# Blocks of 1024 queries in an additive-attention kernel: key parts added on VectorE and GpSimd, one tanh over four units

## The edit

The diagonal key blocks are handled in blocks of 1024 queries (`WIDE`, with h the half); the blocks of earlier keys keep 2048 (h is None). For the diagonal ones VectorE adds the key part to the query part for three of the four units of a round and GpSimd for the fourth, written into the tanh slot; then one activation takes the tanh of all four units in place. All four units of a round start at the same query. The two tanh slots of 2048 become four places of 1024, and the pairs of score banks alternate between blocks. The exponential, the context and both sums work on a half block of up to 1024 queries, with two buffers in place of three. The exponential drops the bias b2, and the epsilon of the denominator is scaled by exp(-b2) instead. The first attention blocks may start when a quarter of the row maxima of the first batch is done. The projections of the queries, the keys and the convolutions are issued as column tiles of 32, the keys' with a smaller weight. The costs that the scheduler counts with are changed too, so the order of the stages is another throughout.

```diff
+WIDE = 1024
...
-NEB = 3
+NEB = 2
+VUNITS = 3
...
+    def lo(self, g=0):
+        return max(self.base, BLK * self.rel + 8 * g)
+
+    def ts(self, g=0):
+        return list(range(self.lo(g) // CHUNK, self.end // CHUNK))
+
+    def part(self, h):
+        return max(self.lo(), WIDE * h), WIDE * h + WIDE
+
+    def bank(self, t):
+        return 2 * self.pair[t // 2] + t % 2
+
+    def diag(self):
+        return self.rel >= 0 and BLK * self.rel >= self.base
...
+            kinds = [(jb, None) for jb in range(SBLK * s)]
+            kinds += [(jb, 0) for jb in range(SBLK * s, SBLK * s + SBLK // 2)]
+            kinds += [(jb, 1) for jb in range(SBLK * s, SBLK * s + SBLK)]
+            for jb, h in kinds:
+                x = Block(len(out), b, s, jb, h)
+                if h is None:
+                    x.pair = {0: 0, 1: 1}
+                elif (b, s, h) == (0, 0, 0):
+                    x.pair = {0: 0}
+                else:
+                    x.pair, turn = {h: turn}, 1 - turn
+                for k in x.hs:
+                    x.earlier[k] = latest.get(x.pair[k])
+                    latest[x.pair[k]] = (x.n, k)
+                    x.before[k] = done.get(k)
+                    x.opens[k] = x.before[k] is None or (out[x.before[k]].b, out[x.before[k]].s) != (b, s)
+                    done[k] = x.n
...
+def all_rounds(blocks):
+    out, at, used = [], 0, {}
+    for x in blocks:
+        for g in range(4):
+            R = Round(len(out), x, g)
+            R.slot, R.side = at // 2, at % 2
+            for i in range(2 if x.h is None else 1):
+                q = (at + i) % 4
+                if q in used and used[q] not in R.before:
+                    R.before.append(used[q])
+                used[q] = R.r
+            at = (at + (2 if x.h is None else 1)) % 4
...
+        def add_keys(eng, R, units):
+
+            x, c = R.x, R.cols()
+            for k in units:
+                kg = 16 * x.jb + 4 * k + R.g
+                yield eng(S[:, UNITS * R.slot + k, c], F[:, SUP * x.s + x.lo(R.g):SUP * x.s + x.end], keypart(x.b, kg, kg + 1))
+
+        def scores(x, h):
+
+            lo, hi = x.part(h)
+            return PS[:, 2 * x.pair[h]:2 * x.pair[h] + 2, :].rearrange("p a b -> p (a b)")[:, lo - WIDE * h:hi - WIDE * h]
+
+        def exps(x, h):
...
+            def A(r):
+                R = rounds[r]
+                slots_free(pool, R)
+                inputs_ready(pool, R.x)
+                for last in add_keys(lambda y, z, key: pool.tensor_scalar(y, z, 1.0, key, ALU.mult, ALU.add), R, range(VUNITS, UNITS)):
+                    pass
+                last.then_inc(s_ap, 1)
...
-            def T(R, k):
-                blk, g = blocks[R // 4], R % 4
-                if k == 0 and R >= 2:
-                    act.wait_ge(s_tr, at["tr", (R - 2, PER - 1)])
-                if blk.first and g == 0 and k == 0:
-
-                    act.wait_ge(s_wf, at["wf", ("L5", blk.b, PER * blk.s + PER - 1)])
-                q = blk.start(k, g)
-                kg = 16 * blk.jb + 4 * k + g
-                nc.scalar.activation(S[:, 4 * (R % 2) + k, q:SUP], F[:, SUP * blk.s + q:SUP * blk.s + SUP], ACT.Tanh,
-                                     bias=keypart(blk.b, kg, kg + 1)).then_inc(s_th, 1)
-
-            def E(n, t):
-                blk, e = blocks[n], o.es[n, t]
-                off = blk.off(t)
-                act.wait_ge(s_tr, at["tr", (4 * n + 3, t)])
+            nc.scalar.activation(EPS[:, 0:1], pk("b2"), ACT.Exp, scale=-1.0).then_inc(s_eps, 1)
+
+            def T(r, k):
+                R = rounds[r]
+                x, c = R.x, R.cols()
+                if x.h is None:
+                    if k == 0:
+                        slots_free(act, R)
+                        inputs_ready(act, x)
+                    kg = 16 * x.jb + 4 * k + R.g
+                    nc.scalar.activation(S[:, UNITS * R.slot + k, :], F[:, SUP * x.s:SUP * x.s + SUP], ACT.Tanh,
+                                         bias=keypart(x.b, kg, kg + 1)).then_inc(s_th, 1)
+                else:
+                    act.wait_ge(s_av, at["av", r])
+                    act.wait_ge(s_ap, at["ap", r])
+                    z = S[:, UNITS * R.slot:UNITS * R.slot + UNITS, c]
+                    nc.scalar.activation(z, z, ACT.Tanh).then_inc(s_th, 1)
+
+            def E(n, h):
+                x, e = blocks[n], o.es[n, h]
+                act.wait_ge(s_tr, at["tr", (4 * n + 3, 2 * h + 1)])
                 if e >= NEB:
 
                     old = es[e - NEB]
                     act.wait_ge(s_cx, at["c", old])
                     act.wait_ge(s_ds, at["ds", old])
-                nc.scalar.activation(EB[:, e % NEB, off:CHUNK], PS[:, t, off:CHUNK], ACT.Exp, bias=pk("b2")).then_inc(s_ex, 1)
+                nc.scalar.activation(exps(x, h), scores(x, h), ACT.Exp).then_inc(s_ex, 1)
...
-            def TR(R, t):
-                blk, g = blocks[R // 4], R % 4
-                if R == 0 and t == 0:
-
-                    pe.wait_ge(s_mxd, NPAIR)
-                    pe.wait_ge(s_wf, at["wf", ("L5", 0, PER - 1)])
-                pe.wait_ge(s_th, 4 * R + 4)
-                if g == 0 and blk.before[t] is not None:
-
-                    pe.wait_ge(s_acc, at["acc", (blk.before[t], t)])
-                off = blk.off(t)
+            def TR(r, t):
+                R = rounds[r]
+                x, g, h = R.x, R.g, t // 2
+                if g == 0 and x.n < 24:
+
+                    pe.wait_ge(s_mxd, NPAIR if x.pair[h] else NPAIR // 4)
+                pe.wait_ge(s_th, tanh_done(R))
+                if g == 0 and x.earlier[h] is not None:
+
+                    pe.wait_ge(s_acc, at["acc", x.earlier[h]])
+                lo = max(x.lo(g), CHUNK * t)
+                z = R.cols().start + lo - x.lo(g)
                 for k in range(UNITS):
-                    last = mm(PS[32 * k:32 * k + 32, t, off:CHUNK], w2k[:, g, :],
-                              S[:, 4 * (R % 2) + k, CHUNK * t + off:CHUNK * t + CHUNK], start=(g == 0), stop=(g == 3))
+                    last = mm(PS[32 * k:32 * k + 32, x.bank(t), lo - CHUNK * t:CHUNK], w2k[:, g, :],
+                              S[:, UNITS * R.slot + k, z:z + CHUNK * t + CHUNK - lo], start=(g == 0), stop=(g == 3))
                 last.then_inc(s_tr, 1)
 
-            def C(n, t):
-                blk, e = blocks[n], o.es[n, t]
-                if t == blk.diag:
+            def C(n, h):
+                x, e = blocks[n], o.es[n, h]
+                if x.diag():
                     pe.wait_ge(s_mk, at["mk", n])
                 else:
                     pe.wait_ge(s_ex, e + 1)
-                off = blk.off(t)
-                columns(PS[:, t, off:CHUNK], xt(blk.b, blk.jb), EB[:, e % NEB, off:CHUNK]).then_inc(s_cx, 1)
+                for t in x.ts():
+                    if t // 2 == h:
+                        a = max(x.lo(), CHUNK * t)
+                        last = columns(PS[:, x.bank(t), a - CHUNK * t:CHUNK], xt(x.b, x.jb),
+                                       EB[:, e % NEB, a - WIDE * h:CHUNK * t + CHUNK - WIDE * h])
+                last.then_inc(s_cx, 1)
...
-                mm(y, pk("w1a"), XC[:, :], start=True, stop=True).then_inc(s_ww, 1)
+                columns(y, pk("w1a"), XC[:, :]).then_inc(s_ww, 1)
 
             def L5(b, c):
                 y = fill_waits(pe, ("L5", b, c))
                 pe.wait_ge(s_wf, at["wf", ("L3", b, c)])
-                for r in range(KEYS):
-                    last = mm(y[:, 0:CHUNK // KEYS], w1b[:, r, :], XC[:, r:CHUNK:KEYS], start=(r == 0), stop=(r == KEYS - 1))
+                for i in range(2):
+                    for j in range(4):
+                        last = mm(y[32 * j:32 * j + 32, 0:CHUNK // KEYS], w1b[:, i, :], XC[:, 2 * j + i:CHUNK:KEYS], start=(i == 0),
+                                  stop=(i == 1), skip_group_check=True)
...
-                mm(y, pk("w12"), xn(b, ch), start=True, stop=True).then_inc(s_ww, 1)
+                columns(y, pk("w12"), xn(b, ch)).then_inc(s_ww, 1)
...
-                    last = mm(y[:, BLK * u:BLK * u + BLK], xn(b, ch)[:, BLK * u:BLK * u + BLK], pk("wa"), start=True, stop=True)
+                    last = columns(y[:, BLK * u:BLK * u + BLK], xn(b, ch)[:, BLK * u:BLK * u + BLK], pk("wa"))
...
-                    pe.wait_ge(s_mxd, NPAIR * b + m - 1)
+                    pe.wait_ge(s_mxd, NPAIR * b + m + 1 - max_ahead(b, m))
...
+            def A(r):
+                R = rounds[r]
+                slots_free(dve, R)
+                inputs_ready(dve, R.x)
+                for last in add_keys(lambda y, z, key: v.tensor_scalar(y, z, key, None, ALU.add), R, range(VUNITS)):
+                    pass
+                last.then_inc(s_av, 1)
+
+            def K(n, h):
+                x, e = blocks[n], o.es[n, h]
                 dve.wait_ge(s_ex, e + 1)
-                z = EB[:, e % NEB, off:off + BLK]
+                z = EB[:, e % NEB, x.lo() - WIDE * h:x.lo() - WIDE * h + BLK]
```

(139 more changed lines are left out.)

122 lines of the change are left out of this document (63 added, 59 removed).

## The computation

```python
# layer 0: e1, e2, asm are 1x1 convolutions with PReLU of the group-normed x
score = softmax(einsum('nci,ncj->nij', e1, e2), axis=2)
x = x + einsum('nij,ncj->nci', score, asm)
# layer 1, on tokens t = x transposed, n = layer norm of t
f = einsum('bih,ha->bia', n, W1[:h]); g = einsum('bjh,ha->bja', n, W1[h:])
u = tanh(f[:, :, None, :] + g[:, None, :, :] + b1)        # a runs over 16 units
scores = einsum('bija,a->bij', u, w2[:, 0]) + b2[0]
e = exp(scores) * tril(ones, -1)
w = e / (sum(e, axis=-1, keepdims=True) + 1e-10)
t = t + einsum('bij,bjh->bih', w, n)
# then: gating softmax over tokens, top 8 tokens of each expert, two-layer gelu experts, scatter-add
```

## Where the time went without the edit

| what | value |
|---|---|
| median of three runs | 5648.32 us |
| the profiled execution | 5644.24 us, span 5642.1 us |
| PE busy | 5018.4 us (89%) |
| DVE busy | 2650.0 us (47%) |
| ACT busy | 4944.3 us (88%) |
| POOL busy | 2019.8 us (36%) |
| mean granted TensorE clock | 0.95 of full speed |
| chain that ended last | PE 66%, ACT 19%, DVE 8%, issue 5% |
| tanh (L896) | 3072 instructions, 4144.5 us |

### Its profile

How to read it: one execution, slowest core, us unless ns; L and a number is a source line. 1 busy time by engine, 2 the same in 40 slices (tenths; PEclk the granted TensorE clock), 3 DMA queues, 4 the chain that set the end, 5 groups by cost and what they waited for, 6 DMA issues and landing times.

```text
span 5642.1 us, 91535 instructions
## 1 busy us (share of the span) xinstructions
PE 5018.4 (89%) x38551; PEld 1556.1 (28%) x38551; DVE 2650.0 (47%) x3558; ACT 4944.3 (88%) x4186; POOL 2019.8 (36%) x1643
## 2 busy tenths in 40 slices
PE   6999989999999979999999988999999976666657
PEld 2323322222233332222333332222333321111113
DVE  8864556544454566544454566544444560000142
ACT  0139999999999989999999989999999999999960
POOL 1475521135555411135565411135555511111110
PEclk8999999999999979999999979999999998888977
DMA  0000000000000010000000010000000010000028
GB/s 30 12 20 5 16 28 1 1 9 12 10 16 11 29 33 1 1 8 12 10 16 10 22 40 1 1 9 10 12 11 16 18 48 1 1 1 1 6 108 292
DMA packets 39496, 125.27 MB, mean 22 GB/s; under 512 B 4464, under 2 KB 5424, under 8 KB 31984
## 3 DMA queue, kind: packets, MB, share of 16 engines
q1 hardware_dynamic: 38272, 119.03, 6.3%
q10 hardware_dynamic: 816, 0.39, 0.0%
HBM read 89.85 MB, written 29.56 MB: 21 GB/s over the span
## 4 chain that ended last, share of the span: by engine, by line
PE 66%; ACT 19%; DVE 8%; issue 5%; POOL 1%; DMA 0%; ACTq 0%; DVEq 0%; POOLq 0%; SPq 0%
PE ps L959 24%; PE ps L944 21%; ACT tanh_slots L896 17%; PE ps L982 9%; PE ps L1072 7%; DVE row_max_parts L1357 3%; PE ps L1033 1%; PE ps L1119 1%; ACT exp_scores L908 1%; PE ps L1010 1%; PE ps L1027 1%; DVE e_and_minus_max L1344 0%; ACT _tokens_second_and_probs L913 0%; PE ps L1135 0%; DVE _tokens_second_and_probs L1381 0%
## 5 line engine op out<-in xcount | busy, mean ns | idle before, releaser
L896 ACT ACTIVATE tanh_slots<-query_part,key_part 128x2048 f32<-128x2048 f32 (+41 forms) x3072 | 4144.5, 1426 | 75.3 <-PE ps L959 74.0
L959 PE MATMUL ps<-tanh_slots,packed 128*32 128x512 f32 (+2 forms) x18432 | 2101.0, 593 | 368.1 <-ACT tanh_slots L896 340.8
L851 POOL TENSOR_TENSOR context_and_exp_sums<-context_and_exp_sums,exp_scores 128x512 f32<-128x512 f32 (+3 forms) x544 | 640.2, 1197 | 1934.0 <-ACT exp_scores L908 1452.7
L959 PEld LDWEIGHTS ps<-tanh_slots,packed 128*32 128x32 f32 x18432 | 569.8, 115 | 1771.6 <-issue 977.5
L1357 DVE TENSOR_REDUCE row_max_parts<-ps 128x1 f32<-128x1024 f32 x512 | 608.2, 1220 | 335.7 <-PE ps L1072 320.7
L1381 DVE TENSOR_TENSOR _tokens_second_and_probs<-ps,e_and_minus_max 128x1024 f32<-128x1024 f32 x342 | 417.3, 1220 | 707.8 <-PE ps L982 386.6
L1217 DVE TENSOR_TENSOR context_and_exp_sums<-context_and_exp_sums,ps 128x512 f32<-128x512 f32 (+3 forms) x544 | 342.1, 637 | 754.5 <-PE ps L944 752.4
L944 PE MATMUL ps<-_tokens_second_and_probs,asm_tokens 128*32 128x512 f32 x5472 | 650.1, 596 | 1.3 <-ACT _tokens_second_and_probs L913 1.3
L865 POOL TENSOR_TENSOR conv_prob_sums<-conv_prob_sums,_tokens_second_and_probs 128x512 f32<-128x512 f32 x320 | 413.8, 1293 | 624.6 <-ACT _tokens_second_and_probs L913 621.9
L1072 PE MATMUL ps<-e_and_minus_max,e_twice 64*128 64x512 f32 x2048 | 536.9, 625 | 65.2 <-DVE row_max_parts L1357 58.1
L982 PE MATMUL ps<-e_twice,e_and_minus_max 64*128 64x512 f32 x2048 | 575.5, 639 | 12.4 <-DVE _tokens_second_and_probs L1381 5.5
(11 more groups left out here) (163 smaller groups left out, 2693.8 us busy)
## 6 DMA issues: line engine op xcount, KB each, us to landing
y_scratch<-residual_chunks SPq DMA_DIRECT2D x64, 256.0 KB, 2.0
tanh_slots<-in_wg SPq DMA_DIRECT2D x16, 1024.0 KB, 11.1
residual_chunks<-y_scratch SPq DMA_DIRECT2D x63, 256.0 KB, 2.8
residual_chunks<-in_x SPq DMA_DIRECT2D x32, 256.0 KB, 2.7
e_and_minus_max<-p_scratch SPq DMA_DIRECT2D x32, 256.0 KB, 3.3
query_part<-in_x SPq DMA_DIRECT2D x4, 1024.0 KB, 5.0
normed_tokens_first<-in_x SPq DMA_DIRECT2D x4, 1024.0 KB, 7.1
p_scratch<-e_twice SPq DMA_DIRECT2D x4, 1024.0 KB, 6.7
```

Source lines behind the costliest of these rows:

```text
L851: pool.tensor_tensor(dst, dst, src, ALU.add).then_inc(s_ds, 1)
L896: nc.scalar.activation(S[:, 4 * (R % 2) + k, q:SUP], F[:, SUP * blk.s + q:SUP * blk.s + SUP], ACT.Tanh, bias=keypart(blk.b, kg, kg + 1)).t ...
L959: last = mm(PS[32 * k:32 * k + 32, t, off:CHUNK], w2k[:, g, :], S[:, 4 * (R % 2) + k, CHUNK * t + off:CHUNK * t + CHUNK], start=(g == 0), ...
```

## Forecast, written ahead of the run

TensorE was to bound the overlapped part (4400 us) and ScalarE the last attention half (795); with 240 for the experts the sum was 5435. Earlier attention starts and higher bank turnover gave a little back: 5410 us, range 5290 to 5530.

## On the chip

Slower: a run takes 8.6% more time than it did.

The changed kernel takes 6135.98 us in the median (6128.91 to 6142.95, 4 runs), against 5647.77 us for the kernel before, measured beside it. The ratio is 1.0863 with a 95% interval of 1.0845 to 1.0882. The forecast was 5410 us.

What follows compares the result with a forecast made beforehand.

Steps and rivals of the forecast that it cites:

- ScalarE's busy time falls by about 330 us: Whole kernel: ScalarE's 4944 us fall by about 330, from fewer tanh (346), 82 more for added columns, shorter exponentials (64).
- The shorter exponentials: Score exponentials on ScalarE: 576 become 320, each with about 0.25 us fixed, so 64 us less.
- VectorE's added columns cost 0.5 to 1.0 ns each, 0.9 to 1.7 ms, still under the span: Key-part additions on VectorE: about 1.67 million columns, 0.9 to 1.7 ms onto 2650 us, still under the span.
- GpSimd gets at most 1.3 ms more: Key-part additions on GpSimd: 0.56 million columns at no more than 2.3 ns, 1.3 ms on top of 2020 us.
- TensorE's busy time falls by 50 us at most: Key projection on TensorE: eight passes, 69 us, become narrow column tiles, 50 us less at most.
- The overlapped part goes over to TensorE, 4400 us, then 795 and 240: 5435 us: Convolution overlapping attention: TensorE bounds it, 4400 us; last attention half on ScalarE 795; expert stage 240; sum 5435.
- Slower if the additions queue ahead of the convolution's score subtraction and slow GpSimd, 5750 us: VectorE's program order: additions queue before that subtraction, slow GpSimd's, both stall TensorE's chain, about 5750 us; chance of slower 0.08.
- The 1280 tanh less: Diagonal blocks on ScalarE: 2048 tanh before, 768 after, each with about 0.27 us fixed, so 346 us less.

## Review

### Why the prediction was wrong

The main cause of the loss: VectorE's additions of the key part and GpSimd's instructions hold each other up, so that an addition of 1024 columns takes 1250 ns instead of 747, and VectorE becomes the bound in the diagonal stretches, busy for 584.5 of 600 us. With GpSimd's operations cut to 8 columns and all of VectorE's additions whole, the same kernel in the same order took 5478.8 us instead of 6136; with all additions of the key part cut to 8 columns it took 5499.75 us. Both are faster than before (5647).

The trace of the changed kernel shows the hold-up instruction by instruction. 380 of VectorE's 816 additions of 1024 columns took 741 ns on average. The other 436 took 1693 ns, and each of them began while a GpSimd instruction was running and ended 0.54 to 0.56 us after that instruction did, however long it was. It goes the other way too: with GpSimd's additions cut to 8 columns, the 195 that met no addition of VectorE took 273 ns, and of the others one took 4.95 us.

The Trainium skill, "SBUF — State Buffer", section "Who interferes with whom", says that VectorE's tensor_scalar can enter a mode in which it uses the SBUF ports that it shares with GpSimd, and that the one that starts second then blocks until the first is done. The trace agrees: each of the 436 long additions outlasts the GpSimd instruction that ran at its start, by the same half microsecond.

Point by point:

- **ScalarE's busy time falls by about 330 us.** Right in mechanism, 263 measured. The fixed cost of a tanh was read from the mean durations of two shapes as 0.27 us. Instructions in a row overlap a little (3072 narrow tanh of 888 ns add up to 2728 us, but keep ScalarE busy for 2450), so what an instruction less gives back is less: with four tanh put back in place of each wide one, 2304 more instructions cost 480 us of busy time, 0.21 us each. 1280 x 0.21 = 269 us instead of 346. The shorter exponentials gave 84 us instead of 64 (359.8 to 275.5).
- **VectorE's added columns cost 0.5 to 1.0 ns each, 0.9 to 1.7 ms, still under the span.** This is the step that failed, twice. The additions took 2128 us for 1.67 million columns, 1.27 ns each. With GpSimd quiet they took 1221 us, 0.73 ns each, inside the range: what the sum left out, without a reason, is the 907 us in which they are held up. Its price was read from a VectorE instruction of 512 columns in the preparation of the convolution, 513 ns, and nothing in the sum said what that would become with GpSimd at work beside it. And the total was held against the whole span, though the additions belong to the diagonal blocks alone: there VectorE was full (97%), while in a stretch mostly of earlier keys it was busy for 322.9 of 600 us. Its share of the span, 76%, hides this.
- **GpSimd gets at most 1.3 ms more.** This held: its additions took 850.1 us. That they would hold up VectorE had no term.
- **TensorE's busy time falls by 50 us at most.** The key projection did fall, from 68.6 to 21.1 us, but TensorE's busy time rose by 106 us. With GpSimd's operations short it fell by 67.
- **The overlapped part goes over to TensorE, 4400 us, then 795 and 240: 5435 us.** This sum stood on a VectorE that keeps up. As the change stands it doesn't apply: ScalarE waits 624.5 us more for VectorE than before, and its saving of 263 us is gone. The part up to the last matmul of the convolution attention, which was to become shorter by some 150 us, became 598 us longer (4471 to 5069). With GpSimd's operations cut to 8 columns the sum is near, 5478.8 us measured with TensorE busy for 4951.8 of 5477, but partly by luck: that part then takes 4450 us, 21 less than before and not 150, and the rest up to the last tanh 827 instead of 988 us, 161 less and not 55 (the sum set the border some 80 us later).
- **Slower if the additions queue ahead of the convolution's score subtraction and slow GpSimd, 5750 us.** This named what came, given a chance of 0.08 and priced 386 us too low. The queueing is seen: ScalarE's waits for those subtractions grew from 389.1 to 680.6 us, and TensorE stood idle for 275.2 us before its matmuls of the convolution scores instead of 12.4. The slowing went both ways: VectorE's additions suffered as well as GpSimd's 512-column sums, which rose from 1293 to 1430 ns.
- **Hidden in the sum: the price of the narrower blocks.** The 1280 tanh less are a net figure: splitting the diagonal work into halves of 1024 makes 1024 more, if each keeps its bias, and the wide tanh saves 2304. With the changed kernel's blocks but without the additions it took 5745.63 us, ratio 1.0184 (1.0164 to 1.0204) to before. The wide tanh must first earn that back; with GpSimd quiet it does (5745.6 to 5478.8), with GpSimd at work the kernel takes 390 us more instead. The kernel without the additions has its own order of stages, so these differences hold an unknown share of order.

A rival was that the order of the stages, laid out with costs that proved too low, makes the engines wait in turn. In the very order of the changed kernel, short operations on GpSimd brought 657 us back, so that order doesn't lose the time by itself. With only the scheduler's costs set to the measured ones the kernel took 6283.59 us, 2.4% more. So telling the scheduler the true costs didn't cure the loss; but order has a say of over 2%, and whether some other order could bring back part of it, by keeping the two engines' instructions apart, stays open.

Which of GpSimd's work disturbs? With its key addition short, 5819.14 us and 1017 ns for VectorE's addition; with its sums short, 5518.48 us and 893 ns. The sums of exponentials and probabilities, which were there before the change, do more harm in all than the added unit (618 against 317 us), though less for each us that GpSimd was relieved of (1667 against 461). The two gains don't add up: with both short it is 657 us. Whether putting all four units on VectorE would pay wasn't run; the sums would still be there.

### What to carry to other kernels

An engine that is half idle over the span isn't free: read its busy time in the stretch where the new work will run, add the new work there, and ask what the others run beside it. Work moved to VectorE as SBUF-to-SBUF additions is to be priced with GpSimd running, here at 1.7 times its time with GpSimd quiet (1250 to 747 ns). The factor is this schedule's: the kernel laid out with other costs had 1025 ns. It depends on how often an addition begins beside a GpSimd instruction and how long that still runs. And what one ScalarE instruction less gives back is the difference of busy time per instruction, not the intercept of the mean durations (0.21 against 0.27 us).

### What the runs showed that was not expected

- Instructions that were in the kernel before get their share. VectorE's 512-column addition of two SBUF inputs into the residual is much shorter with GpSimd quiet. The three lines are of the kernel before, the changed one and the one with all of GpSimd's operations short:

```profile
L1239 DVE TENSOR_TENSOR residual_chunks<-residual_chunks,tmp_low 128x512 f32<-128x512 f32 x32 | 32.8, 1026 | 1.1
```
```profile
L1370 DVE TENSOR_TENSOR residual_chunks<-residual_chunks,tmp_low 128x512 f32<-128x512 f32 x32 | 41.2, 1287 | 1.1
```
```profile
L1380 DVE TENSOR_TENSOR residual_chunks<-residual_chunks,tmp_low 128x512 f32<-128x512 f32 x32 | 22.2, 693 | 1.1
```

  The same section of the Trainium skill's "SBUF — State Buffer" says that an instruction of VectorE with two SBUF inputs contends with a GpSimd instruction that reads SBUF; 693 against 1287 ns agrees.
- VectorE's instructions that read PSUM don't change: the row maxima take 1220, 1222 and 1222 ns in the same three kernels, the score subtractions 1220, 1213 and 1217.
- A short addition is held up as well. With GpSimd's sums whole, an addition of 8 columns on VectorE averaged 379 ns: the 353 that met no GpSimd instruction took 220 ns, the longest of all took 2.44 us.
- A kernel in which VectorE was busy for 320 us less, through another order, took 148 us longer.
